# Conv/attention hybrid on one core: accumulator tiles swapped between the denominators' two sets, the second layer norm ahead of the last sums, and one bias product for four chunks

## The chip, the cores and the metric

The kernel runs on one core of a Trainium2 chip. The metric is the device time of one execution in microseconds, as the median of several executions. All operands that the change touches are float32.

## What is computed

The input x has four images of 128 channels by 64 x 64 positions, so each of the four batches is a 128 x 4096 matrix. Cut to its structure, the reference is:

```python
# layer 0: group norm, four-head attention over 4096 positions, projection
x = x + conv_attention(groupnorm(x))        # softmax(q k^T / sqrt(32)) v, 4 heads of 32
# layer 1
t = tokens(x)                               # (batch, 4096, 128)
t = t + mamba_fwd(ln(t)) + mamba_bwd(ln(t)) # "second layer norm" is this ln
t = t + moe(ln(t))                          # 8 experts, the two best of them weighted
# moe: gates g (8 numbers a token, 6 of them zero)
#   out[c] = sum_e g[e] * (x @ We[e])[c] + sum_e g[e] * be[e][c]
```

The last sum over the experts' biases is the "bias product" of this case: a matrix of 8 x 128 biases times 8 gates for every token.

## The kernel before

The program is written out by hand, engine by engine, with semaphores between them; the order of instructions in each engine's stream is the order of the source. A loop over four batches runs these stages:

- **Q, K, V** (about 25 us a batch): products of XH, the normalised input, with the weights.
- **Attention** (some 860 us a batch): eight query tiles t of 512 queries. In each, 32 key tiles kt: TensorE makes the scores (L585), ScalarE the exponentials into one of six slots of PR (L896), TensorE multiplies them with the values (L563). The softmax denominators are sums of all the exponentials. GpSimd adds 22 of the 32 key tiles into ACCP (L1144) and starts DMAs that add the other 10 into ACCD (L1133, L1136). The two sets of accumulators alternate with t: set 0 lies in AR at column 12291 and up, set 1 in XH. `denominators(t)` on TensorE (L571 to L576) sums ACCD and then ACCP over the partitions by products with ones, four heads side by side; VectorE inverts the result in four parts (`inverted`, L1366) and multiplies (`normalised`, L1373), TensorE projects (`project`, L554), VectorE adds the result to X (`residual`, L1378). For tiles 0 to 6 this lies inside the next tile. For the last tile, t = 7, whose accumulators are set 1, in XH, it lies in the next stage.
- **Second layer norm** (`to_tokens` to `step_inputs`, some 40 us a batch): eight groups of 512 positions. `to_tokens` (TensorE, L615) turns X, `tokens` (ScalarE, L908) copies it, `moments` (VectorE, L1409, L1412) takes mean and variance, `deviations` (ScalarE, L913) and `inverse` (VectorE, L1417, L1419) make the factors, `centred` (ScalarE, L922) writes the normalised group into TC, `to_columns` (TensorE, L625) turns it back, `columns` (ScalarE, L927) writes it over XH, and `step_inputs` (TensorE, L632) makes the step sizes. On TensorE, iteration t holds to_tokens(t), to_columns(t-2) and step_inputs(t-3). Since `columns` writes over set 1, `denominators(7)` stands ahead of to_columns(0), in iteration 2, and `project(7)` in iteration 4. VectorE has inverted(7) and normalised(7) in iteration 2 and residual(7) in iteration 4. to_tokens(7) needs the residual. TC lies in AR over what was set 0.
- **Scan** (`half`, some 415 us a batch): the two Mamba directions over 32 chunks of 128 tokens.
- **Third layer norm and router** (some 50 us a batch).
- **Experts** (some 90 us a batch): 32 chunks c of 128 tokens. `experts(c)` is two products of 512 columns (L802), each of two passes. `sums(c)` adds the bias product (L822) and the mixed experts, turned (L824), in one of two PSUM banks for each group of four chunks. `gates(g)` (L812) turns the gates of a group, ScalarE copies them into GTS (L1069). VectorE weighs four experts and adds the token (L1625), ScalarE the other four (L1077), GpSimd adds them up in three steps (L1205, L1207, L1212) into MIX. ScalarE stores each finished group (L1088). In TensorE's stream iteration c is experts(c+2), gates (when c mod 4 is 1), sums(c). In the first three batches ScalarE and VectorE also prepare the next batch there (L1082, L1272 and small ones).

Of the kernel before, what the change touches and what calls it, by code (L numbers as in the profile page):

```python
# [106 lines left out]
def hybrid_kernel(nc, x, consts, wqk_rows, wqkv, wproj, bproj, win, convw, convw_bc, convb, alog, dtb, dskip,  # L107
                  normw, wout, wrouter, brouter, wexp, bexp, out):
    with ExitStack() as ctx:
# [110 lines left out]
        MVC = QF[:, 704:768].rearrange("p (c k) -> p c k", c=NK)  # L220
        RSC = QF[:, 768:800]
        NSC = QF[:, 800:832]
        TC = [AR[:, 12291 + 512 * i:12803 + 512 * i].rearrange("p (c n) -> p c n", c=GROUP) for i in range(2)]

        def qf(i):
            return QF[:, 2048 + 256 * i:2304 + 256 * i]
# [235 lines left out]
        def _(pe):  # L462
# [22 lines left out]
            for b in range(B):  # L485
# [81 lines left out]
                def denominators(t):  # L567

                    pe.wait_ge(x1_done, b * NQ + t + 1)
                    pe.wait_ge(dma_added, 16 * ((b * NQ + t + 1) * NDMA))  # L570
                    for h in range(HEADS):  # L571
                        mm(PS[DH * h:DH * h + DH, 7, :], ONES[:, 0:DH], ACCD[t % 2][:, h, :], start=True, stop=False)
                    pe.wait_ge(pool_added, (b * NQ + t + 1) * NPOOL + 1)
                    for h in range(HEADS):
                        i = mm(PS[DH * h:DH * h + DH, 7, :], ONES[:, 0:DH], ACCP[t % 2][:, h, :], start=False, stop=True)
                    i.then_inc(den_ready, 1)  # L576

                def tile(t):
# [57 lines left out]
                for t in range(NQ + 3):  # L636
                    if t < NQ:
                        to_tokens(t)
                    if t == 2:
                        denominators(NQ - 1)  # L640
                    if 2 <= t < NQ + 2:
                        to_columns(t - 2)
                    if t == 4:
                        project(NQ - 1)
                    if t >= 3:
                        step_inputs(t - 3)
# [168 lines left out]
                def sums(c):  # L815

                    g, n = c // GROUP, c % GROUP
                    if n == 0:
                        pe.wait_ge(gates_copied, b * NG + g + 1)
                        if g >= 2:  # L820
                            pe.wait_ge(x_final, b * NG + g - 1)
                    mm(PS[:, 4 + g % 2, 128 * n:128 * n + 128], Be[:, :], GTS[g % 2][0:NE, 128 * n:128 * n + 128], start=True, stop=False)  # L822
                    pe.wait_ge(e3_mixed, (b * NK + c + 1) * 3)
                    mm(PS[:, 4 + g % 2, 128 * n:128 * n + 128], MIX[c % 2], IDENT, start=False, stop=True).then_inc(e3_summed, 1)  # L824

                experts(0)
                experts(1)
# [15 lines left out]
        def _(act):  # L843
# [14 lines left out]
            for b in range(B):  # L858
# [65 lines left out]
                def columns(t):  # L924

                    act.wait_ge(c_back, b * NQ + t + 1)
                    A(XH[:, 3 + t * QT:3 + t * QT + QT], PS[:, 2 + t % 2, :], ACT.Copy).then_inc(c_columns, 1)  # L927

                for t in range(NQ + 2):
                    if t < NQ:  # L930
                        tokens(t)
                    if 1 <= t <= NQ:
                        deviations(t - 1)
                    if t >= 2:
                        columns(t - 2)
                    if 1 <= t <= NQ:
                        centred(t - 1)
# [166 lines left out]
        def _(pool):  # L1104
# [15 lines left out]
            for b in range(B):  # L1120

                def tile(t):
                    g = b * NQ + 1 + t
                    wait_alone(pool, den_ready, g)
                    for kt in range(1, NK):
                        probs = PR[:, (t * NK + kt) % SLOTS, :, :]
                        if kt in DMA_TILES:
                            n, row = DMA_TILES.index(kt), probs.rearrange("p h q -> p (h q)")
                            wait_alone(pool, probs_ready, g * UNITS + HEADS * (kt + 1) + 2)
                            if n == 0:  # L1130
                                if t > 0:
                                    wait_alone(pool, dma_added, 16 * ((g - 1) * NDMA))
                                pool.dma_start(ACCD[t % 2].rearrange("p h q -> p (h q)"), row).then_inc(dma_added, 16)  # L1133
                            else:
                                wait_alone(pool, dma_added, 16 * ((g - 1) * NDMA + n))
                                pool.dma_start(ACCD[t % 2].rearrange("p h q -> p (h q)"), row, accum_op=ALU.add).then_inc(dma_added, 16)  # L1136
                        elif kt in POOL_TILES:
                            k = POOL_TILES.index(kt)
                            pool.wait_ge(probs_ready, g * UNITS + HEADS * (kt + 1) + 2)
                            if k == 1:  # L1140
                                g_.tensor_tensor(ACCP[t % 2], PR[:, (t * NK + POOL_TILES[0]) % SLOTS, :, :], probs, ALU.add).then_inc(pool_added, 2)
                            else:
                                pool.wait_ge(pool_added, (g - 1) * NPOOL + k + 1)
                                g_.tensor_tensor(ACCP[t % 2], ACCP[t % 2], probs, ALU.add).then_inc(pool_added, 1)  # L1144

                for t in range(NQ):
                    tile(t)
# [68 lines left out]
        def _(dve):  # L1216
# [81 lines left out]
            for b in range(B):  # L1298
# [123 lines left out]
                for t in range(NQ + 1):  # L1422
                    if t < NQ:
                        moments(t)
                    if t >= 1:
                        inverse(t - 1)
                    if t == 2:
                        for part in range(PARTS):
                            inverted(NQ - 1, part)
                        normalised(NQ - 1)  # L1430
                    if t == 4:
                        residual(NQ - 1)

                S = Steps(dve, c_dve, b, C_DVE)
# [243 lines left out]
```

## Time and profile before

| | us |
|---|---|
| median of 3 runs | 5971.35 (5968.53 to 5975.34) |
| the profiled execution, its own time | 5974.17 |
| its span, first to last instruction | 5972.1 |
| TensorE busy | 5545.2 (93%) |
| VectorE busy | 4693.9 (79%) |
| ScalarE busy | 4051.7 (68%) |
| GpSimd busy | 4008.2 (67%) |
| mean granted TensorE clock | 0.925 |

The busy shares are averages over stages of different kinds; a stage's own limit is read from the chain of waits and from the instructions in order of time. A float32 matmul of the program appears as two LDWEIGHTS (row PEld, the weight load) and two MATMUL records (row PE): it runs in two passes. A granted clock of 1.00 is TensorE's upper level (2.4 GHz), 0.50 its lower (1.2 GHz).

### The profile page before, as it was taken

What the parts mean: (1) busy time and instruction counts of PE and PEld (TensorE: products, weight loads), DVE (VectorE), ACT (ScalarE), POOL (GpSimd) and SP (SyncE); (2) the same over time, 40 slices, a digit from 0 to 9 for tenths busy, and PEclk for the clock granted to TensorE, in tenths of its full rate; (3) what the DMA queues carried; (4) which work ended last, traced back from release to release, by engine and by line L of the source; (5) the groups of instructions that cost most, each with busy time, mean ns of one, the idle gap of its engine ahead of it and who ended that gap; (6) DMA issues with size and microseconds to landing.
All of it is one profiled execution on the core that took longest, in us unless ns stands there. A gap on an engine that the chain in (4) does not pass through costs nothing.

```text
span 5972.1 us, 86193 instructions
## 1 busy us (share of the span) xinstructions
PE 5545.2 (93%) x28988; PEld 2458.5 (41%) x28988; DVE 4693.9 (79%) x10108; ACT 4051.7 (68%) x9148; POOL 4008.2 (67%) x2938
## 2 busy tenths in 40 slices
PE   5999998997899998899789999899978999989997
PEld 2222225664322222666432222266642222226664
DVE  7888846996788883699688888379968888827985
ACT  1788886664288788666438887866643878786664
POOL 1899995552199999455219999945532999984553
PEclk7999998997799999799779999989977999998997
DMA  2455551000155555000025555500002555540000
GB/s 60 103 117 112 114 113 37 1 1 1 47 113 114 114 111 119 23 1 1 1 58 116 113 115 109 113 16 1 1 1 69 119 112 115 110 99 2 1 1 15
DMA packets 80936, 386.56 MB, mean 65 GB/s; under 512 B 20328, under 2 KB 33520, under 8 KB 39024
## 3 DMA queue, kind: packets, MB, share of 16 engines
q0 software_dynamic: 46080, 335.56, 26.6%
q1 hardware_dynamic: 34416, 45.50, 2.9%
q8 instruction: 231, 3.78, 0.3%
q14 instruction: 209, 1.71, 0.1%
HBM read 10.86 MB, written 8.39 MB: 3 GB/s over the span
## 4 chain that ended last, share of the span: by engine, by line
PE 66%; DVE 17%; ACT 6%; POOL 4%; DMA 3%; issue 3%; SPq 0%; ACTq 0%; POOLq 0%; DVEq 0%
PE PS L563 15%; PE PS L585 14%; PE PS L540 13%; DVE SM L1332 4%; PE PS L802 4%; DVE AR L1459 3%; PE PS L671 2%; POOL XH L1144 2%; PE PS L704 2%; PE PS L725 2%; PE PS L706 2%; ACT AR L896 2%; PE PS L709 2%; PE PS L701 1%; ACT AR L960 1%
## 5 line engine op out<-in xcount | busy, mean ns | idle before, releaser
L896 ACT ACTIVATE AR<-PS,SM 128x512 f32<-128x512 f32 x4096 | 2486.9, 689 | 780.7 <-PE PS L585 746.8
L1325 DVE TENSOR_REDUCE SM<-PS 128x1 f32<-128x512 f32 x3584 | 2223.2, 681 | 344.6 <-PE PS L540 343.5
L1144 POOL TENSOR_TENSOR AR<-AR 128x2048 f32<-128x2048 f32 x320 | 1243.0, 3885 | 62.7 <-ACT AR L896 36.8
L1144 POOL TENSOR_TENSOR XH<-XH,AR 128x2048 f32<-128x2048 f32 x320 | 1241.6, 3880 | 56.9 <-ACT AR L896 30.9
L585 PE MATMUL PS<-QST,KST 98*128 98x512 f16 x3072 | 1136.2, 385 | 74.3 <-ACT AR L896 70.2
L563 PE MATMUL PS<-AR,XT 128*32 128x512 f32 x8192 | 1091.7, 605 | 16.2 <-ACT SM L881 14.8
L540 PE MATMUL PS<-KST,QST 96*128 96x512 f16 x2560 | 992.2, 389 | 11.3 <-DVE SM L1332 10.4
L1161 POOL TENSOR_SCALAR AR<-AR,ConvW 128x128 f32<-128x128 f32 x512 | 304.7, 608 | 664.7 <-ACT AR L958 512.7
L585 PEld LDWEIGHTS PS<-QST,KST 98*128 98x128 f16 x3072 | 288.0, 97 | 1073.8 <-ACT AR L896 882.4
L1459 DVE SCALAR_TENSOR_TENSOR AR<-PS,ConvW,AR 128x128 f32<-128x128 f32 x1536 | 420.2, 343 | 45.4 <-ACT AR L960 33.4
L955 ACT ACTIVATE AR<-PS 128x131 f32<-128x131 f32 x256 | 71.9, 281 | 519.9 <-PE PS L671 519.9
L585 PE MATMUL PS<-SM,KST 98*128 98x512 f16 x1024 | 391.0, 382 | 1.1 <-DMA SM<-MR 1.0
L540 PE MATMUL PS<-KST,SM 96*128 96x512 f16 x1024 | 390.3, 381 | 0.2
L540 PEld LDWEIGHTS PS<-KST,QST 96*128 96x128 f16 x2560 | 250.4, 98 | 316.3 <-DVE SM L1325 129.8
L1205 POOL TENSOR_TENSOR AR<-AR 128x256 f32<-128x256 f32 x128 | 92.9, 726 | 399.1 <-ACT AR L1077 399.1
L1133 POOL DMA_DIRECT2D AR<-AR x16 | 9.9, 617 | 483.6 <-ACT AR L896 482.9
L563 PEld LDWEIGHTS PS<-AR,XT 128*32 128x32 f32 x8192 | 161.9, 107 | 349.3 <-ACT AR L896 294.6
L977 ACT ACTIVATE AR<-PS,QS 128x128 f32<-128x128 f32 x1024 | 293.4, 383 | 6.6 <-PE PS L685 6.6
L704 PE MATMUL PS<-AR 128*128 128x64 f32 x2048 | 295.3, 268 | 0.0
L1332 DVE TENSOR_REDUCE SM<-PS 128x4 f32<-128x2048 f32 x128 | 282.0, 2283 | 5.0 <-PE PS L529 5.0
L704 PEld LDWEIGHTS PS<-AR 128*128 128x128 f32 x2048 | 281.4, 199 | 0.0
L529 PE MATMUL PS<-KST,QST 96*128 96x512 f16 x512 | 232.0, 607 | 47.7 <-DVE SM L1332 44.7
(239 smaller groups left out, 9019.2 us busy)
## 6 DMA issues: line engine op xcount, KB each, us to landing
AR<-AR POOLq DMA_DIRECT2D x160, 1024.0 KB, 7.0
XH<-AR POOLq DMA_DIRECT2D x160, 1024.0 KB, 7.0
KST<-AR SPq DMA_DIRECT2D x96, 128.0 KB, 2.4
QST<-QS SPq DMA_DIRECT2D x288, 32.0 KB, 1.9
X<-x SPq DMA_DIRECT2D x16, 512.0 KB, 7.2
out<-AR SPq DMA_DIRECT2D x4, 2048.0 KB, 6.3
SM<-QS SPq DMA_DIRECT2D x96, 32.0 KB, 1.9
QST<-MR SPq DMA_DIRECT2D x48, 4.0 KB, 1.7
```

The costliest lines, as they stand in the source:

```text
L540: mm(PS[:, c % NM, :], QST[t % 3][0:QROWS, h, 128 * qs:128 * qs + 128], KST[0:QROWS, h, kg * 512:kg * 512 + 512], start=True, stop=True).t ...
L563: i = mm(PS[DH * h:DH * h + DH, 6, :], XT[:, kt, DH * h:DH * h + DH], PR[:, slot, h, :], start=(kt == 0), stop=(kt == NK - 1))
L585: mm(PS[:, SCORES + (t * UNITS + u) % NS, :], KST[:, h, 128 * kt:128 * kt + 128], q[:, h, :], start=True, stop=True).then_inc(scores_ready, 1)
L704: mm(PS[:, 4 * d + 2, HP * h:HP * h + HP], LD[d][:, h, :], XDT[d][:, h, :], start=False, stop=(h % 2 == 1), skip_group_check=True)
L802: k = mm(PS[:, 2 * (c % 2) + e, :], XN[:, c, :], We[:, 4 * e:4 * e + 4, :].rearrange("p e n -> p (e n)"), start=True, stop=True)
L896: A(PR[:, (t * NK + kt) % SLOTS, h, :], PS[:, SCORES + (t * UNITS + u) % NS, :], ACT.Exp, scale=SC[:, 2:3]).then_inc(probs_ready, 1)
L977: k = A(LD[d][:, h, :], PS[:, 4 * d + 2, 128 * h:128 * h + 128], ACT.Exp, bias=NCS[:, d, c, h:h + 1])
L1144: g_.tensor_tensor(ACCP[t % 2], ACCP[t % 2], probs, ALU.add).then_inc(pool_added, 1)
L1161: g_.tensor_scalar(BP[d][:, k, :], XB[d][:, o:o + 128], ConvW[:, d, 2, k + 1:k + 2], None, ALU.mult).then_inc(bc_conv[d], 1)
L1325: v.tensor_reduce(MX[t % 2][:, h * 4 + qs, kg:kg + 1], PS[:, PLACE["max", t, n] % NM, :], AX.X, ALU.max).then_inc(wide_done, 1)
L1332: v.tensor_reduce(MX[0][:, hq, 4 * half:4 * half + 4], PS[:, 4 * (i % 2):4 * (i % 2) + 4, :], AX.X, ALU.max).then_inc(wide_done, 4)
L1459: S.did(v.scalar_tensor_tensor(out=U[d][:, f, :], in0=PS[:, 4 * d, 131 * f + o:131 * f + o + 128], scalar=ConvW[:, d, f, k:k + 1], in1=U[d ...
```

## The change

It has three parts.

1. The accumulators' sets are exchanged: tile t uses set (t + 1) mod 2, so the last tile's are set 0, in AR, and XH is free once tile 6's denominators are made. TC, which lay over set 0, moves to AR columns 8192 to 9215, inside slot 4 of PR.
2. In the second layer norm, `denominators(7)` goes from ahead of to_columns(0) in iteration 2 to behind to_columns(2) in iteration 4 and `project(7)` from iteration 4 to iteration 6; VectorE's part of both moves along. ScalarE gets one new wait ahead of the stage, on GpSimd having added key tile 26 of the last query tile (the last user of slot 4).
3. The bias product is made once for a group of four chunks, over 512 columns, where it was made for each chunk over 128. The mixed experts of each chunk are added onto it as before.

```diff
-        TC = [AR[:, 12291 + 512 * i:12803 + 512 * i].rearrange("p (c n) -> p c n", c=GROUP) for i in range(2)]
+        TC = [AR[:, 8192 + 512 * i:8704 + 512 * i].rearrange("p (c n) -> p c n", c=GROUP) for i in range(2)]
@@ denominators(t), TensorE (the same index change at the four uses in GpSimd's stream)
-                        mm(PS[DH * h:DH * h + DH, 7, :], ONES[:, 0:DH], ACCD[t % 2][:, h, :], start=True, stop=False)
+                        mm(PS[DH * h:DH * h + DH, 7, :], ONES[:, 0:DH], ACCD[(t + 1) % 2][:, h, :], start=True, stop=False)
...
@@ second layer norm, TensorE
-                    if t == 2:
-                        denominators(NQ - 1)
                     if 2 <= t < NQ + 2:
                         to_columns(t - 2)
                     if t == 4:
+                        denominators(NQ - 1)
+                    if t == 6:
                         project(NQ - 1)
@@ sums(c), TensorE
                     if n == 0:
                         pe.wait_ge(gates_copied, b * NG + g + 1)
                         if g >= 2:
                             pe.wait_ge(x_final, b * NG + g - 1)
-                    mm(PS[:, 4 + g % 2, 128 * n:128 * n + 128], Be[:, :], GTS[g % 2][0:NE, 128 * n:128 * n + 128], start=True, stop=False)
+                        mm(PS[:, 4 + g % 2, :], Be[:, :], GTS[g % 2][0:NE, :], start=True, stop=False, skip_group_check=True)
                     pe.wait_ge(e3_mixed, (b * NK + c + 1) * 3)
-                    mm(PS[:, 4 + g % 2, 128 * n:128 * n + 128], MIX[c % 2], IDENT, start=False, stop=True).then_inc(e3_summed, 1)
+                    mm(PS[:, 4 + g % 2, 128 * n:128 * n + 128], MIX[c % 2], IDENT, start=False, stop=True, skip_group_check=True).then_inc(e3_summed, 1)
@@ second layer norm, ScalarE
+                act.wait_ge(pool_added, (b * NQ + NQ - 1) * NPOOL + upto(POOL_TILES, 26) + 1)
                 for t in range(NQ + 2):
@@ second layer norm, VectorE
-                    if t == 2:
+                    if t == 4:
                         for part in range(PARTS):
                             inverted(NQ - 1, part)
                         normalised(NQ - 1)
-                    if t == 4:
+                    if t == 6:
                         residual(NQ - 1)
```

## Rows read from the trace of the kernel before

**Rows 1.** Page, part 4: the chain that ended last, by engine
```profile
PE 66%; DVE 17%; ACT 6%; POOL 4%; DMA 3%; issue 3%; SPq 0%; ACTq 0%; POOLq 0%; DVEq 0%
```
**Rows 2.** Chain of waits, experts stage of batch 0 (1451 to 1512 us), by line
```profile
by line: PE PS L802 64.8%; PE PS L824 16.3%; PE PS L822 15.8%; PE PS L812 3.6%
```
**Rows 3.** Busy time by stretch (PE, PEld, DVE, ACT, POOL, clock, DMA, GB/s)
```profile
1451.30:1512.20 60.90, 60.90 (x207) 29.23 (x206) 40.07 (x103) 36.17 (x112) 37.66 (x69) 1.00 0.00 1
915.00:959.00 44.00, 28.30 (x151) 22.45 (x148) 19.26 (x87) 26.43 (x59) 10.99 (x5) 0.65 0.11 21
```
**Rows 4.** Instructions in time (start, us, engine, line, tiles), experts stage, TensorE
```profile
1464.49 1.88 PE L802 MATMUL PS<-We,AR 128*128 128x512 f32 x4
1464.93 0.19 PEld L802 LDWEIGHTS PS<-We,AR 128*128 128x128 f32 x1 [0.24 <-issue]
1465.36 0.19 PEld L802 LDWEIGHTS PS<-We,AR 128*128 128x128 f32 x1 [0.24 <-issue]
...
1466.31 0.29 PEld L822 LDWEIGHTS PS<-AR,Be 8*128 8x128 f32 x2 [0.76 <-issue]
...
1466.72 0.49 PE L824 MATMUL PS<-K,AR 128*128 128x128 f32 x2
...
1467.05 1.88 PE L802 MATMUL PS<-We,AR 128*128 128x512 f32 x4
...
1470.89 0.09 PEld L812 LDWEIGHTS PS<-K,QS 128*8 128x8 f32 x1 [0.24 <-issue]
...
1471.32 0.60 PE L812 MATMUL PS<-K,QS 128*8 128x128 f32 x4
```
**Rows 5.** The same view, scan stage: 128-column passes behind one another
```profile
1292.20 0.71 PE L725 MATMUL PS<-Wout,SM 128*128 128x128 f32 x4
...
1292.75 0.39 PE L701 MATMUL PS<-Ddiag,AR 128*128 128x128 f32 x2
```
**Rows 6.** The same view, experts stage: a group's fourth chunk on ScalarE and GpSimd
```profile
1471.95 0.59 ACT L1069 ACTIVATE AR<-PS 8x512 f32<-8x512 f32 x1 [1.84 <-PE PS L812]
...
1474.95 0.46 POOL L1212 TENSOR_TENSOR AR<-AR 128x128 f32<-128x128 f32 x1
```
**Rows 7.** The same view, the experts stage's last chunk in batch 0
```profile
1528.39 0.58 PE L824 MATMUL PS<-K,AR 128*128 128x128 f32 x2 [1.30 <-POOL AR L1212]
```
**Rows 8.** The same view, second layer norm of batch 0, its first groups
```profile
905.16 8.06 POOL L1144 TENSOR_TENSOR XH<-XH,AR 128x2048 f32<-128x2048 f32 x2
...
913.76 12.01 POOL L1144 TENSOR_TENSOR XH<-XH,AR 128x2048 f32<-128x2048 f32 x3
...
915.77 1.09 ACT L908 ACTIVATE XT<-PS 128x512 f32<-128x512 f32 x2
...
921.87 1.65 ACT L922 ACTIVATE AR<-XT,QS 128x128 f32<-128x128 f32 x4 [3.40 <-DVE QS L1419]
...
925.83 1.93 PE L575 MATMUL PS<-XH,K 128*32 128x512 f32 x8 [4.34 <-POOL XH L1144]
...
927.69 1.11 PE L625 MATMUL PS<-K,AR 128*128 128x128 f32 x4
927.83 3.40 DVE L1366 RECIPROCAL PS<-PS 128x128 f32<-128x128 f32 x4 [2.04 <-PE PS L575]
...
931.26 0.69 DVE L1373 TENSOR_TENSOR SM<-SM,PS 128x512 f32<-128x512 f32 x1
...
931.93 1.71 PE L632 MATMUL PS<-Wdt,XH 128*128 128x8 f32 x8
```
**Rows 9.** The same view: a steady group (batch 0), the projection's group (batch 3)
```profile
943.97 0.87 DVE L1409 BATCH_NORM_STATS2 QS<-XT 128x6 f32<-128x128 f32 x4 [2.19 <-ACT XT L908]
...
947.82 0.87 DVE L1409 BATCH_NORM_STATS2 QS<-XT 128x6 f32<-128x128 f32 x4 [2.20 <-ACT XT L908]
...
5367.99 0.87 DVE L1409 BATCH_NORM_STATS2 QS<-XT 128x6 f32<-128x128 f32 x4 [2.20 <-ACT XT L908]
...
5373.48 0.87 DVE L1409 BATCH_NORM_STATS2 QS<-XT 128x6 f32<-128x128 f32 x4 [2.33 <-ACT XT L908]
```

More of the change, by code:

```diff
@@ L571, in denominators @@
                     for h in range(HEADS):
[L572 removed]
+                        mm(PS[DH * h:DH * h + DH, 7, :], ONES[:, 0:DH], ACCD[(t + 1) % 2][:, h, :], start=True, stop=False)
                     pe.wait_ge(pool_added, (b * NQ + t + 1) * NPOOL + 1)
                     for h in range(HEADS):
[L575 removed]
+                        i = mm(PS[DH * h:DH * h + DH, 7, :], ONES[:, 0:DH], ACCP[(t + 1) % 2][:, h, :], start=False, stop=True)
                     i.then_inc(den_ready, 1)
@@ L1132, in tile @@
                                     wait_alone(pool, dma_added, 16 * ((g - 1) * NDMA))
-                                pool.dma_start(ACCD[t % 2].rearrange("p h q -> p (h q)"), row).then_inc(dma_added, 16)
+                                pool.dma_start(ACCD[(t + 1) % 2].rearrange("p h q -> p (h q)"), row).then_inc(dma_added, 16)
                             else:
                                 wait_alone(pool, dma_added, 16 * ((g - 1) * NDMA + n))
-                                pool.dma_start(ACCD[t % 2].rearrange("p h q -> p (h q)"), row, accum_op=ALU.add).then_inc(dma_added, 16)
+                                pool.dma_start(ACCD[(t + 1) % 2].rearrange("p h q -> p (h q)"), row, accum_op=ALU.add).then_inc(dma_added, 16)
                         elif kt in POOL_TILES:
@@ L1140, in tile @@
                             if k == 1:
-                                g_.tensor_tensor(ACCP[t % 2], PR[:, (t * NK + POOL_TILES[0]) % SLOTS, :, :], probs, ALU.add).then_inc(pool_added, 2)
+                                g_.tensor_tensor(ACCP[(t + 1) % 2], PR[:, (t * NK + POOL_TILES[0]) % SLOTS, :, :], probs, ALU.add).then_inc(pool_added, 2)
                             else:
                                 pool.wait_ge(pool_added, (g - 1) * NPOOL + k + 1)
-                                g_.tensor_tensor(ACCP[t % 2], ACCP[t % 2], probs, ALU.add).then_inc(pool_added, 1)
+                                g_.tensor_tensor(ACCP[(t + 1) % 2], ACCP[(t + 1) % 2], probs, ALU.add).then_inc(pool_added, 1)
                 for t in range(NQ):
```

## The prediction

> **What bounds the kernel now.** First the chain that ended last, by engine: TensorE holds 66% of it, more than all others together [rows 1], so time is to be won where TensorE is the chain, and an edit elsewhere pays only where its stage's chain is something else. The change touches two stages, so I read each by itself. In the experts stage the chain is nothing but TensorE: the experts' products, the turned mix, the bias product at 15.8%, and the gates [rows 2]; TensorE is busy for all of the 60.9 us, VectorE for 40, ScalarE for 36, GpSimd for 38, and the granted clock is 1.00, the upper level [rows 3]. Each microsecond taken from TensorE there shortens the span until another engine takes over. In the second layer norm TensorE is busy for 28 of 44 us at a mean granted clock of 0.65 [rows 3]; the instructions in order of time show a handing round between ScalarE, VectorE and TensorE, with two long stalls.
>
> **Part 3 of the change, the bias product.** Read one chunk on TensorE [rows 4]. The four passes of the experts' products start 0.43 us apart (1464.93 to 1465.36), their weight loads lying inside the pass before. They start at 1464.49, so their streaming ends at 1464.49 + 4 x 0.43 = 1466.21. The bias' weight load starts at 1466.31, the mix's product at 1466.72, the next experts' at 1467.05: 2.55 us a chunk, of which 0.83 is bias and mix. A 128-column pass of float32 behind another of the same kind takes 0.11: four passes and one load from 1292.20 to 1292.75 [rows 5]. Four such passes would be 0.44; the missing 0.39 lies around the bias' 8-row weights, about 0.2 ahead of the bias and 0.2 behind it (a gap of 0.10 and a load of 0.10 that no pass covers). The load of the gates' 128-row product, by contrast, starts at 1470.89, 0.43 before its product at 1471.32, so inside the experts' last pass [rows 4]. I take it that a change between 8 and 128 rows is what keeps the load from running ahead.
>
> A chunk without a bias product is then 1.72 + 2 x 0.11 = 1.94 us, 0.61 less. The first chunk of a group keeps both gaps, and its two bias passes stream 512 columns, 0.43 each in place of 0.11: 2 x 0.32 = 0.64 more, 3.19 us. The last three biases of a batch (chunks 29 to 31) are no gain: TensorE waits 1.30 us there for GpSimd's last mix [rows 7], a chain that starts with the last experts' product and keeps its length. On the chain are chunks 0 to 28: 21 lose 0.61 (12.8 us) and 8 gain 0.64 (5.1 us). 7.7 us a batch, 30.8 for four. The bounds are a load that is not hidden (rival B) and nothing below it, since the passes' streaming is fixed by their columns.
>
> Does another engine take over? A group of four falls from 3 x 2.55 + 2.98 = 10.63 to 10.63 - 3 x 0.61 + 0.64 = 9.44 us, by the busy times above VectorE needs 40/60.9 x 10.63 = 7.0 of it, GpSimd 6.6, ScalarE 6.3. The nearest thing is a group's fourth chunk, whose mix comes late because ScalarE first copies the gates: from the gates' product at 1471.32 to the end of L1212 at 1474.95 + 0.46 = 1475.41 are 4.09 us [rows 4, 6]. After the change TensorE asks for it 0.43 (gates) + 0.22 (mix) + 1.94 + 1.72 = 4.31 after that product. 0.2 us are left, which I count as enough.
>
> **Parts 1 and 2, the second layer norm.** The exchange of the sets costs nothing: the same adds on the same engines, and the set only says where GpSimd's 4.0 us adds (8.06 for two [rows 8]) are written. ScalarE's new wait, with the whole stage queued behind it, is for key tile 26. Its add is the first of the two at 905.16, done by about 909.2, while ScalarE's first copy of the stage starts at 915.77 [rows 8]: 6.6 us of cover, and nothing if that is gone but GpSimd's lag.
>
> The gain: GpSimd's last three adds end at 913.76 + 12.01 = 925.77, the denominators' second half runs from 925.83, and to_columns(0) starts at 927.69, though its input was ready at 921.87 + 1.65 = 923.52. After the change it starts there: 4.1 us earlier, and the later groups follow [rows 8].
>
> What it gives back: a steady group takes 3.85 us (943.97 to 947.82) [rows 9], a ring of copy, moments, inverse and centring with TensorE just keeping up at its lower level. Iteration 4 now holds the denominators. Call T the start of to_columns(2); the next moments would start at T + 4.3 (one group, and 0.46 from the copy). TensorE at the lower level: to_columns 0.9, then two halves of 1.86 (925.83 to 927.69), so the result is there at T + 4.7; then VectorE, which must do the inversion (3.40) and the product (0.69) ahead of the next moments [rows 8]: T + 8.8. That is 4.5 late, less the 0.4 us that the same VectorE work costs before: 4.1. At the upper level to_columns and the halves halve, and it is about 2.3 us less. Meanwhile TensorE does step_inputs (1.71) and to_tokens(5), T + 7.4 at the lower level, so both stand within a microsecond of each other. The projection's group costs now 5.49 in place of 3.85 (5367.99 to 5373.48) [rows 9]; in iteration 6 it meets the same neighbours, and the residual stands right ahead of to_tokens(7). I take 0.5 us more, between -1 and +1.5. Sum a batch: -4.1 + 4.1 + 0.5 = +0.5, or -1.8 at the upper level. For four: +2, between -7 and +6. The stage is at 0.65 of the clock, 0.3 above the lower level alone [rows 3], so I take the lower level's value.
>
> **Sum.** -30.8 + 2.0 = -28.8 us. From the profiled execution (5974.17; its span is 5972.1) that is 5945.4; this execution lies 2.8 above the median of the runs, so 5971.35 - 28.8 = 5942.6, say 5943.
>
> **Rivals.**
> B: the load is not pulled ahead of the mix's product, because that product carries a wait on GpSimd. For it: the mix is the one product whose load starts late in every chunk. Against it: the gates' product carries a wait as well and its load is hidden [rows 4]. Then a plain chunk is 2.15, saves 0.40, and a batch saves 21 x 0.40 - 5.1 = 3.3: 13.2 us, 5960. The Trainium skill's page "TensorE: Matmul & The Clock Gate" (Part 3, the mechanism) says that a weight load overlaps a running matmul only where it uses another group of rows. By that rule the mix's load, of all 128 rows, would lie open behind the experts' product, and the time would be this rival's; the rows of the gates' load contradict it here.
> C: the mix becomes the limit of the experts stage. It decides once the fourth chunk's chain is over 0.2 us longer than counted. Each of 7 groups a batch would then wait about 0.3 us: 28 x 0.3 = 8 us less gain, 5951.
> D: the denominators' 16 passes make TensorE dense enough in iteration 4 that it gets its upper level in the norm stage. Then that part gives -1.8 to -2.5 a batch in place of +0.5: 5933.
> E, slower: TensorE's clock in the experts stage. Before, it has the upper level from 1451 us on [rows 3]. If the changed rhythm (short chunks, a long one) brought it down, each 10 us of the stage at the lower level would cost 5. From 6 us lost a batch less than 0.2% is gained, from 7.2 on it is a loss, and from 10.2 us a batch (20 us of the stage at the lower level) it is one that can be measured: 5984. Against it: TensorE stays busy without a gap [rows 3]. The page named above says (Part 1) that idleness lowers the clock; it gives no reason for a fall in a stage without idle time.
>
> **How the numbers follow.** The forecast's own case has 0.62, between 5937 and 5949; B 0.08, C 0.14, D 0.12, E 0.04. From 5932 to 5955 the forecast, C and D lie inside, and what is left out is B and E. A measurement of this kernel can tell 0.2%, 12 us, from no change. Faster by more than that: the forecast, C, D and a little of B, 0.90; within: the most of B and a little of E, 0.07; slower: 0.03.
>
> **What would show it.** In the experts stage: starts of L802 1.94, 2.37, 1.94 and 3.19 us apart in place of 2.55, 2.98, 2.55 and 2.55; 64 records of L822 in place of 256; the weight load of L824 inside the last pass of L802 for three chunks of four; each batch's stage 7.7 us shorter. If the plain chunk is 2.15, B is right; if L824 waits for L1212 in each group, C. In the norm: L625 starts within 0.1 us of the end of the first L922; the moments (L1409) of the sixth group come 7 to 8 us after those of the fifth, those of the eighth some 5.5 after the seventh; no wait of L908 on GpSimd; the stage's end within 1 us of where it was. The prediction is wrong if the stages between the two change, or if the norm ends over 2 us earlier or later.

## The result, and the profile after

The changed kernel takes 5930.18 us (median of 3 runs, 5924.16 to 5932.23) where the kernel before took 5971.35. The ratio is 0.9928, with a 95% interval of 0.9906 to 0.9951. That is 41.2 us less, where 28.8 were forecast; the time lies just below the range. The profiled execution took 5924.16 us, its span 5922.1.

The page, parts 1 and 4, answers to [rows 1]. TensorE is busy for 62 us less and holds 71% of the chain.

```profile
PE 5483.3 (93%) x28796; PEld 2419.9 (41%) x28796; DVE 4696.8 (79%) x10108; ACT 4048.4 (68%) x9148; POOL 4007.0 (68%) x2938
...
PE 71%; DVE 14%; ACT 5%; DMA 4%; POOL 3%; issue 3%; SPq 0%; ACTq 0%; POOLq 0%; DVEq 0%
```

Chain of waits, experts stage of batch 0 (1449.04 to 1512.91 us). It answers to [rows 2]: the bias product L822 went from 15.8% to 11.5% of a shorter stage, and no other engine entered. Below it the chain's pieces (start, length, what) around the first chunk of a group, whose bias passes L822 take 1.05 us: 3.18 us from L802 to L802.

```profile
by line: PE PS L802 72.7%; PE PS L824 11.7%; PE PS L822 11.5%; PE PS L812 4.1%; PE PS L479 0.2%
...
1453.09 1.72 PE PS L802 x4
1454.80 1.05 PE PS L822 x2
1455.86 0.42 PE PS L824 x2
1456.27 1.72 PE PS L802 x4
```

Busy time by stretch (columns as in [rows 3]): the experts stage from the fifth chunk to the last, and the second layer norm of batch 0. TensorE is still without a gap at the upper level; VectorE needs 47 of 63.9 us.

```profile
1449.04:1512.91 63.87, 63.87 (x204) 29.52 (x203) 46.95 (x124) 42.45 (x133) 43.72 (x82) 1.00 0.00 1
914.34:958.83 44.49, 28.73 (x147) 23.57 (x148) 19.11 (x86) 26.71 (x59) 10.85 (x5) 0.64 0.11 21
```

Instructions in order of time, experts stage (the added wait moved every line behind L928 by 1: L1212 is now L1213, L1069 is L1070). These answer to [rows 4, 6].

```profile
1465.56 1.88 PE L802 MATMUL PS<-We,AR 128*128 128x512 f32 x4
1467.28 0.60 PE L812 MATMUL PS<-K,QS 128*8 128x128 f32 x4
...
1467.94 1.88 PE L802 MATMUL PS<-We,AR 128*128 128x512 f32 x4
...
1469.23 0.19 PEld L824 LDWEIGHTS PS<-K,AR 128*128 128x128 f32 x1 [0.24 <-issue]
1469.66 0.38 PE L824 MATMUL PS<-K,AR 128*128 128x128 f32 x2
1469.88 1.88 PE L802 MATMUL PS<-We,AR 128*128 128x512 f32 x4
1470.92 0.46 POOL L1213 TENSOR_TENSOR AR<-AR 128x128 f32<-128x128 f32 x1
...
1471.43 0.36 PEld L824 LDWEIGHTS PS<-K,AR 128*128 128x128 f32 x2 [0.50 <-POOL AR L1213]
1471.60 0.38 PE L824 MATMUL PS<-K,AR 128*128 128x128 f32 x2
1471.82 1.88 PE L802 MATMUL PS<-We,AR 128*128 128x512 f32 x4
```

Read the starts of L802: 1465.56, 1467.94, 1469.88, 1471.82, so 2.38, 1.94, 1.94 us apart. The mix's weight load at 1469.23 lies inside the last expert pass, 0.43 ahead of its product. The fourth chunk's mix is done at 1470.92 + 0.46 = 1471.38 and its product starts at 1471.60, 0.22 us later. But the mix is the product's weights, so it is the load that waits for it: it starts at 1471.43, 0.17 ahead of its product in place of 0.43. The shortest lead of a load without loss in these traces is 0.11 (experiment 5), so some 0.06 us were left, an estimate from these two rows.

VectorE and TensorE in the second layer norm of batch 0, which answer to [rows 8]:

```profile
921.07 1.65 ACT L922 ACTIVATE AR<-XT,QS 128x128 f32<-128x128 f32 x4 [3.35 <-DVE QS L1420]
...
922.77 1.11 PE L625 MATMUL PS<-K,AR 128*128 128x128 f32 x4 [6.38 <-ACT AR L922]
...
931.03 0.87 DVE L1410 BATCH_NORM_STATS2 QS<-XT 128x6 f32<-128x128 f32 x4 [2.19 <-ACT XT L908]
...
931.62 1.86 PE L572 MATMUL PS<-AR,K 128*32 128x512 f32 x8
...
933.30 1.03 PE L575 MATMUL PS<-AR,K 128*32 128x512 f32 x8
...
934.41 3.40 DVE L1367 RECIPROCAL PS<-PS 128x128 f32<-128x128 f32 x4 [1.72 <-PE PS L575]
...
938.45 0.87 DVE L1410 BATCH_NORM_STATS2 QS<-XT 128x6 f32<-128x128 f32 x4
...
942.30 0.87 DVE L1410 BATCH_NORM_STATS2 QS<-XT 128x6 f32<-128x128 f32 x4 [2.19 <-ACT XT L908]
...
947.78 0.87 DVE L1410 BATCH_NORM_STATS2 QS<-XT 128x6 f32<-128x128 f32 x4 [2.33 <-ACT XT L908]
```

L625 starts 0.05 us after the first L922 ends. The sixth group's moments come 7.42 us after the fifth's (931.03 to 938.45), the eighth's 5.48 after the seventh's. Over the twelve stages of three traces of the changed kernel the sixth group's step is 7.20 to 8.34 us, 7.87 in the mean, and six of the twelve are 8.33 or 8.34.

**Where the time went.** The stages are cut at starts and ends of TensorE's lines (the first L500, the first L529, the end of the last L563, of the last L632, of the last L725, the first L802). Each value is the sum over four batches, in us. "Before" is the mean of four traces of the old program, "after" of three of the new one; in three of these seven, ScalarE was held up in one stage (experiments 3 and 4), and that time is taken off. (By these cuts the stages of the kernel before are 24, 841, 44, 429, 42 and 99 us a batch in the order of the program; the lengths in its description are rougher.)

| | before | after | difference | forecast |
|---|---|---|---|---|
| experts | 397.0 | 365.8 | -31.3 | -30.8 |
| second layer norm | 175.5 | 177.8 | +2.3 | +2.0 |
| scan | 1714.5 | 1708.8 | -5.7 | 0 |
| Q, K, V | 94.2 | 90.8 | -3.4 | 0 |
| attention | 3363.1 | 3360.1 | -3.0 | 0 |
| third layer norm | 169.4 | 169.4 | 0.0 | 0 |

The sum is -41.1. Both terms of the forecast are met in the mean; the missing 12 us lie in three stages whose code is the same. The two profiled executions by themselves lie further apart (spans 50.0 us): the experts stage gave 37.3 there, 6.1 of it in the first four chunks, which took 22.4 to 23.0 us in batches 0 to 2 of the kernel before and 20.6 in its batch 3 and in all four of the changed one. In the mean of the traces these first chunks take 87.0 us over four batches in both kernels. Two kinds of stretch can be named in the unchanged stages. First the kernel before, busy time by stretch, at the end of batch 0's experts and the start of batch 1's Q, K, V (1528.8), and the scan's head in batch 3:

```profile
1528.80:1532.10 3.30, 3.30 (x5) 1.32 (x5) 0.60 (x1) 1.28 (x2) 0.00 (x0) 0.51 0.57 238
...
5404.00:5433.80 29.80, 27.80 (x90) 17.74 (x90) 15.06 (x47) 10.80 (x36) 10.09 (x17) 0.51 0.01 2
```

The same two places in the changed kernel:

```profile
1518.70:1522.00 3.30, 3.30 (x16) 2.06 (x15) 1.16 (x2) 2.33 (x4) 0.00 (x0) 1.00 0.59 233
...
5367.50:5384.00 16.50, 15.10 (x47) 9.36 (x47) 8.55 (x25) 5.52 (x19) 4.88 (x8) 0.50 0.01 2
5384.00:5395.00 11.00, 11.00 (x67) 7.71 (x67) 9.47 (x28) 7.48 (x27) 7.27 (x12) 0.99 0.01 2
```

In the kernel before, TensorE starts Q, K, V at its lower level in each of the batches 1 to 3 (0.51 in the row), and the stage takes 23.2 to 23.5 us; in the changed one it starts at 1.00 and takes 21.8. The clock is all of this difference: in all 42 Q, K, V stages of batches 1 to 3 in the 14 traces, the time is 21.8 us and 0.49 us more for each microsecond at the lower level, within 0.02. The scan's head in batch 3 stayed at the lower level for 29.8 us before and for 16.5 after, and that scan took 432.73 where the other three took 426.3 to 427.2.

The attention's 3.0 us are of another kind. Most of them (2.5) lie in the eighth query tile: 3.6 us less in batches 2 and 3, 0.2 less in batch 1 and 1.3 more in batch 0. ScalarE waits there for a DMA that reads the slot it will write. The last wait in the attention of batch 2, first before and then after:

```profile
3867.51 2.42 ACT L896 ACTIVATE AR<-PS,SM 128x512 f32<-128x512 f32 x4 [2.50 <-DMA XH<-AR]
...
3842.99 2.42 ACT L896 ACTIVATE AR<-PS,SM 128x512 f32<-128x512 f32 x4 [0.36 <-DMA AR<-AR]
```

That wait is 2.4 to 2.7 us in all four traces of the old program and 0.4 in two of three of the changed one; in the third ScalarE waits 2.8 us for a DMA a few microseconds earlier.

### The profile page after: what moved, and what is told of

Same layout as the page of the kernel before. It is cut to its first block, busy times and chain, and to the rows that moved or that the text cites. A ratio compares the mean times of both kernels' runs of the same rounds, so it can differ in the third digit from the quotient of the medians.

```text
span 5922.1 us, 85813 instructions
## 1 busy us (share of the span) xinstructions
PE 5483.3 (93%) x28796; PEld 2419.9 (41%) x28796; DVE 4696.8 (79%) x10108; ACT 4048.4 (68%) x9148; POOL 4007.0 (68%) x2938
## 4 chain that ended last, share of the span: by engine, by line
PE 71%; DVE 14%; ACT 5%; DMA 4%; POOL 3%; issue 3%; SPq 0%; ACTq 0%; POOLq 0%; DVEq 0%
PE PS L563 14%; PE PS L585 14%; PE PS L540 13%; DVE SM L1333 4%; PE PS L802 4%; PE PS L671 3%; PE PS L704 3%; PE PS L725 2%; PE PS L706 2%; PE PS L709 2%; PE PS L701 2%; DVE AR L1460 2%; ACT AR L896 2%; POOL AR L1145 1%; PE PS L694 1%
## 5 line engine op out<-in xcount | busy, mean ns | idle before, releaser
L563 PE MATMUL PS<-AR,XT 128*32 128x512 f32 x8192 | 1091.0, 604 | 16.2 <-ACT SM L881 14.8
L563 PEld LDWEIGHTS PS<-AR,XT 128*32 128x32 f32 x8192 | 161.9, 107 | 348.7 <-ACT AR L896 294.0
L529 PE MATMUL PS<-KST,QST 96*128 96x512 f16 x512 | 231.8, 607 | 47.9 <-DVE SM L1333 44.9
```

The source lines that it names most:

```text
L563: i = mm(PS[DH * h:DH * h + DH, 6, :], XT[:, kt, DH * h:DH * h + DH], PR[:, slot, h, :], start=(kt == 0), stop=(kt == NK - 1))
```

## The experiments

Three theories stood at the start. All agree on the two edited stages. They differ on the other 12 us, and all three were about TensorE's clock. P: the places of TensorE's lower level are other ones in each execution, so the excess averages out. Q: they follow from what the old experts stage does on TensorE, so part 3 alone brings it. R: their pattern stands still against the kernel's start, so any displacement changes it. The medians of the kernel before in the three sets of runs were 5973.10, 5971.26 and 5972.17 (15 runs each), and differences below are against the one of the same set.

**1. The kernel before, again.** No edit.

> The kernel before, unchanged, once more, for its trace. In the first trace TensorE was at its lower level in the first few us of Q, K, V in batches 1 to 3 (23.2 to 23.5 us a batch, against 21.8 in the changed kernel), and in the experts stage's first chunks it rose late in batches 0 to 2 (22.4 to 23.0 us up to the fifth chunk, against 20.6). Theory P (it is how the stages happen to fall against the clock's own rhythm in one execution): this trace shows other batches with these stretches, or none, though the program is the same. Theory Q (it follows from the work of the old experts stage): the same stretches in the same batches, within 0.3 us.

5973.84. The same batches show the same stretches, with the same lengths:

```profile
1528.50:1531.80 3.30, 3.30 (x6) 1.27 (x5) 0.66 (x1) 1.28 (x2) 0.00 (x0) 0.51 0.57 238
5403.60:5433.40 29.80, 27.85 (x89) 17.79 (x89) 15.12 (x46) 10.73 (x36) 10.00 (x17) 0.50 0.01 2
```

By P other batches should have them. Q and R both allow it.

**2. Each part alone, and the changed kernel again.** bias_only is the kernel before with part 3 of the change; norm_only is it with parts 1 and 2; after_again is the changed kernel without an edit.

```diff
 bias_only: the kernel before, and
-                    mm(PS[:, 4 + g % 2, 128 * n:128 * n + 128], Be[:, :], GTS[g % 2][0:NE, 128 * n:128 * n + 128], start=True, stop=False)
+                        mm(PS[:, 4 + g % 2, :], Be[:, :], GTS[g % 2][0:NE, :], start=True, stop=False, skip_group_check=True)
 ... (and skip_group_check=True at the mix's product)
 norm_only: the changed kernel, with these lines the other way
```

> The kernel before with part 3 alone (one bias product for four chunks). My theory: each batch's experts stage from the fifth chunk to the last is 63.9 us in place of 71.6, 31 us in all, and the time falls by 31 us where the clock does the same as before: 5940. If the vanished lower stretches belong to this part (theory Q), 10 us more, 5930, and the norm stage is as before. Rival: part 3 alone gives less than 31 because part 1 and 2 gave some of it: above 5945.

> The kernel before with parts 1 and 2 alone (sets exchanged, denominators, projection and VectorE's part moved), bias product as before. My theory: a loss of 0.5 us a batch plus or minus 1, 5973, with the norm stage 0.3 to 1.4 us a batch longer. Rival: these parts bring the part of the gain that the sum missed: 5959 or less.

> The changed kernel once more, with more rounds. 5930 within 5 us. Theory P: the first chunks' 20.6 us and Q, K, V's 21.8 us are not in every batch of this trace. Theory Q: they are, in all.

| | median | difference | ratio | 95% interval |
|---|---|---|---|---|
| bias_only | 5935.67 | -37.4 | 0.9936 | 0.9922 to 0.9949 |
| norm_only | 5961.78 | -11.3 | 0.9983 | 0.9974 to 0.9992 |
| after_again | 5931.75 | -41.4 | 0.9930 | 0.9917 to 0.9942 |

In bias_only the stretch from the fifth to the 31st chunk is 30.7 us shorter over four batches, the changed kernel's 30.95 nearly. In norm_only it has its old length, and the norm stage takes 173.9 us, little under what six traces of the old order show (174.5 to 177.8). Yet the median fell by 11.3, and the interval (-15.5 to -4.8) excludes zero. So the moved denominators bring a gain that their stage doesn't hold; in the trace it lies in the scan (5.2 us under the mean of the old program), the experts' first four chunks (2.3), the norm stage (1.6) and Q, K, V (1.1). bias_only's interval (-46.6 to -30.5) just reaches its stage's -30.8, so that an excess isn't shown there. The parts' gains add up to 48.7, not to 41.4, but with intervals of 5 to 8 us to each side of all three, that the parts don't add up isn't shown. Q as the whole account falls with norm_only, whose experts stage is the old one.

**3. Only a displacement, before.** Two idle ScalarE copies at the head of batch 0's third layer norm; that stage is 1.7 us longer in the trace.

```diff
+                if b == 0:
+                    A(XH[:, 3:1155], K9[:, :, :].rearrange("p k n -> p (k n)"), ACT.Copy)
+                    A(XH[:, 1155:1667], K9[:, 0:4, :].rearrange("p k n -> p (k n)"), ACT.Copy)
                 A(RY.rearrange("p d c -> p (d c)"), SSQ.rearrange("p d c -> p (d c)"), ACT.Sqrt, bias=EPS[:, 0:1], scale=1.0 / DI).then_inc(e_act, 1)
```

> The kernel before with two idle copies on ScalarE, 1664 columns in all, about 1.9 us, on the path at the head of the third layer norm of batch 0 alone. Nothing else changes, but all that follows starts 1.9 us later against the clock's own rhythm. Theory P (the rhythm meets each execution somewhere else, so a shift averages out): the median is 1.9 us above the kernel before. Theory R (the rhythm stands still against the kernel's start, and the order of parts 1 and 2 gained its 11 us by shifting stages against it): the median moves by something else, as much as 10 us down.

5968.45 (11 runs), 2.8 less in place of 1.7 more; ratio 0.9994 [0.9986, 1.0003]. The interval just reaches +1.7, so the median alone settles nothing. In the trace the long scan is no longer batch 3's (now 426.74) but batch 0's (433.06), and that one lies ahead of the inserted copies: the edit can't have caused it. So executions of the same instructions do differ in these stretches, and the two equal traces of experiment 1 were no proof against P.

**4. The displacement again, twice as long before, and in the changed kernel.** The same lines as in 3, twice (3.3 us in the trace) or once in the changed kernel.

> The kernel before with twice the displacement, 3.4 us of idle ScalarE work at the head of the first batch's third layer norm. Theory P: 5971.5 + 3.4 = 5975 us, and all later stages as before on average. Theory R: a displacement alone can take time out of the later stages; with 1.7 us the median fell by 2.8 instead of rising, and a second value below 5971 would bear that out.

> The changed kernel with 1.7 us of idle ScalarE work at the head of the first batch's third layer norm. Stages that hold no fall of TensorE's clock keep their length. Theory P (the places of the lower level average out over executions): 5931.5 + 1.7 = 5933 us. Theory R (the clock's pattern stands still against the kernel's start, and a displacement alone decides how many stretches fall on TensorE's dense stages): anything from 5925 to 5940 but not 5933, with the difference in the QKV stages (1.6 us each) and the scans' heads (5 us each).

shift2_before: 5973.62, +1.5 where 3.3 were added; 1.0004 [0.9995, 1.0012]. shift_after: 5938.43; 0.9943 [0.9929, 0.9956], -33.7, so some 7 us above the changed kernel where 1.7 were added. In the first, batch 1's Q, K, V took 21.79, with the old experts stage, as batch 2's did in norm_only; in the second, batch 1's took 23.46, where the changed kernel's took 21.79. The stretches move, but by experiment 3 they can do so without a displacement, and the intervals of both kernels hold P's value. So R isn't shown.

**5. Is it the change between 8 and 128 rows that opens the weight loads?** The bias weights are padded with zero rows to 128, and the gates are read with all 128 rows; in rows128_each for one product a chunk as before, in rows128_one for the changed kernel's one product a group. The other 120 rows multiply zeros.

```diff
-        Be = sb("Be", [NE, 128])
+        Be = sb("Be", [128, 128])
 ...
 rows128_each:
-   Be[:, :], GTS[g % 2][0:NE, 128 * n:128 * n + 128]
+   Be[:, :], GTS[g % 2][:, 128 * n:128 * n + 128]
 rows128_one:
-   Be[:, :], GTS[g % 2][0:NE, :]
+   Be[:, :], GTS[g % 2][:, :]
```

> The kernel before (bias product for each chunk) with the bias' weights padded from 8 to 128 rows with zeros, the gates' tile used with all its rows. The same columns, the same number of products. My theory of the step between 8 and 128 rows: both open weight loads are covered, a chunk falls from 2.55 to 2.16 us; the stage from the fifth chunk to the last from 71.6 to 61.1, less what VectorE's two extra reductions hold up; 42 us in all, 5931. Rival (a load waits because of the semaphore in the mix's product, or because the bias starts a sum): the chunk stays at 2.55 or falls by 0.2 only, 5973 or 5952.

> The changed kernel with the bias' weights padded to 128 rows: one product for four chunks, and no change of rows. A group's first chunk falls from 3.19 to 2.80, the others stay: 7 x 0.39 = 2.7 us a batch from the fifth chunk on, 61.1, and 0.4 or a little more in the first four: 12 us less than the changed kernel, 5919. Rival (rows don't matter once the bias is rare): 5931.

rows128_each: 5920.43, 0.9912 [0.9898, 0.9925], 50.8 less. rows128_one: 5923.08, 0.9917 [0.9903, 0.9930], 48.2 less. Instructions in order of time, experts stage of rows128_each:

```profile
1467.79 0.19 PEld L822 LDWEIGHTS PS<-AR,Be 128*128 128x128 f32 x1 [0.24 <-issue]
1468.22 0.38 PE L822 MATMUL PS<-AR,Be 128*128 128x128 f32 x2
...
1468.33 0.30 PEld L824 LDWEIGHTS PS<-K,AR 128*128 128x128 f32 x2
...
1468.44 0.39 PE L824 MATMUL PS<-K,AR 128*128 128x128 f32 x2
...
1468.66 1.88 PE L802 MATMUL PS<-We,AR 128*128 128x512 f32 x4
```

The bias' load now starts 0.43 us ahead of its product, inside the last expert pass, and the mix's 0.11 ahead of its own; in [rows 4] the bias' load began with no pass over it and the product behind it waited. A chunk is 2.16 us, 0.39 less than 2.55, with no product less than before. From the fifth chunk to the 31st a batch takes 61.16 us, with one product a group 61.13, against 71.60 before and 63.87 in the changed kernel. The row counts are shown to be the cause: the semaphores, the number of products and the start of the sum are as before. Where between 8 and 128 rows the step lies wasn't run. Padding alone is worth more than merging alone, and merging on top of it brings only 0.03 us a batch: the first chunk's 512 columns (2.80) cost what the other three save (3 x 0.22).

**6. The inversions' burst.** split_spread is the changed kernel with the half of denominators(7) that sums ACCD left ahead of to_columns(0), the half that sums ACCP in iteration 3, and the four inversions two and two in iterations 4 and 5. spread_only has the second edit alone.

```diff
 TensorE, split_spread only (the two halves are functions of their own)
+                    if t == 2:
+                        denominators_dma(NQ - 1)
                     if 2 <= t < NQ + 2:
                         to_columns(t - 2)
-                    if t == 4:
-                        denominators(NQ - 1)
+                    if t == 3:
+                        denominators_pool(NQ - 1)
 VectorE, both
-                    if t == 4:
-                        for part in range(PARTS):
+                    if t in (4, 5):
+                        for part in (2 * t - 8, 2 * t - 7):
                             inverted(NQ - 1, part)
+                    if t == 5:
                         normalised(NQ - 1)
```

> The changed kernel with the norm stage's last sums taken apart: the half of ACCD stays ahead of to_columns(0), where TensorE is idle, the half of ACCP goes behind to_columns(1) in iteration 3, and VectorE inverts two parts each in iterations 4 and 5, the product in 5. If the moved work is late because TensorE and VectorE have it in one piece, as the prediction has it (4.1 us a batch at the lower level), the sixth group's moments come 4.5 to 6 us after the fifth's, not 7 to 8, and the norm stage is 2 to 3 us shorter a batch: 10 us in all, 5921. Rival (the ring is held up by TensorE as a whole, which has as much to do as before): less than 1 us a batch, 5929.

> The changed kernel with VectorE's inversions alone spread (two in iteration 4, two in iteration 5); TensorE's order stays, with both halves of the denominators behind to_columns(2). If the loss of the sixth group is VectorE's burst of 3.4 us, then the norm stage gets 1.7 us a batch shorter, 7 us for four, and the time is about 5924, as with the whole spread. If it is TensorE's two halves (3.7 us at the lower level) that hold up the group, the stage stays within 1 us a batch and the time is about 5931.

split_spread: 5924.57, 0.9920 [0.9907, 0.9934]; spread_only: 5927.87, 0.9927 [0.9914, 0.9939]. The norm stage took 170.0 and 169.2 us over four batches, against 177.0 to 179.0 in three traces of the changed kernel: some 8 us in both, where split_spread was to give 10. VectorE in spread_only, batch 0:

```profile
932.31 0.87 DVE L1410 BATCH_NORM_STATS2 QS<-XT 128x6 f32<-128x128 f32 x4 [2.20 <-ACT XT L908]
...
935.55 1.78 DVE L1367 RECIPROCAL PS<-PS 128x128 f32<-128x128 f32 x2 [1.58 <-PE PS L575]
937.62 0.87 DVE L1410 BATCH_NORM_STATS2 QS<-XT 128x6 f32<-128x128 f32 x4 [0.29 <-ACT XT L908]
...
939.19 1.77 DVE L1367 RECIPROCAL PS<-PS 128x128 f32<-128x128 f32 x2
941.60 0.86 DVE L1410 BATCH_NORM_STATS2 QS<-XT 128x6 f32<-128x128 f32 x4
```

The sixth group comes 5.31 us after the fifth (7.42 in the changed kernel) and the seventh 3.98 after that (3.85). Over four batches the sixth group's step is 5.24 to 6.30, 5.71 in the mean, against 7.87: of the 4.0 us by which it was late, 2.2 are gone and 1.9 are left, and the second pair costs 0.1. So VectorE's burst was about half of the delay. In what is left VectorE no longer holds the ring: in the row of 937.62 it waits for ScalarE's copy, and TensorE has turned that group behind its two halves. In split_spread, with TensorE's halves apart as well, the delay stands a group earlier (the fifth group's step is 5.94) and is as large, 2.1 us, so that taking them apart gains nothing that shows in the stage. spread_only's whole time fell by only 3 us against the two medians of the changed kernel (5930.18 and 5931.75), with one scan of 433.54 in the trace: again what the clock does elsewhere is as large as the edit.

**7. Both improvements.** split_spread with rows128_one.

> The changed kernel with both improvements at once: bias weights and gates of 128 rows in the group's one bias product, and the last tile's denominators taken apart (the half that sums the DMA's adds ahead of to_columns(0), the half that sums GpSimd's adds in iteration 3, the inversions two and two in iterations 4 and 5). By the stages' own sums: the experts stage saves 0.39 us for each of 28 groups (10.9 us) on the changed kernel, the norm stage 8 us. From 5931 us that is 5912; if the places of TensorE's lower level move the time by up to 5 us, 5907 to 5917. If the two savings do not add up, as with the two parts of the change, it stays nearer to 5920.

5913.54 (5907.22 to 5918.24), ratio 0.9903 [0.9890, 0.9917]: 58.6 us less than the kernel before and some 17 less than the changed one. Its experts stage, by stretch:

```profile
1447.20:1508.33 61.13, 61.13 (x203) 30.72 (x202) 46.58 (x123) 42.18 (x133) 43.52 (x81) 1.00 0.00 1
```

The norm stage takes 169.5 us over four batches. Both savings are there in full (8 us, and 4 x 2.74 = 11.0), and the time is the expected 5912 within 2 us.

**All runs against their own stages.** For each kernel: the difference of the medians, less what its edited stages show in the trace. The experts stage is counted from the fifth chunk on here, since the first four differ by 5 us between two traces of the changed kernel; for the norm stage, which varies by 2 to 3 us between traces of one order, the mean of the traces of its order is taken. The figures hold within 0.3 us.

| | difference | edited stages | rest |
|---|---|---|---|
| the changed kernel | -41.2 | -29.8 | -11.4 |
| norm_only | -11.3 | +1.5 | -12.8 |
| bias_only | -37.4 | -30.8 | -6.6 |
| rows128_each | -50.8 | -41.8 | -9.0 |
| rows128_one | -48.2 | -39.9 | -8.3 |
| split_spread | -46.7 | -36.7 | -10.0 |
| spread_only | -44.3 | -38.1 | -6.2 |
| spread_norm_rows128 | -58.6 | -47.8 | -10.8 |
| shift_after | -33.7 | -28.1 | -5.6 |
| shift_before | -2.8 | +1.7 | -4.5 |
| shift2_before | +1.5 | +3.3 | -1.8 |

The rest is negative in every row, from -2 to -13. For the two displacements of the kernel before, whose intervals are some 10 us wide, it can't be told from nothing; for norm_only (11 runs) and the changed kernel's repetition (5 runs, -49.6 to -34.6 against -29.8) it can. The first three runs of the changed kernel reach from -56.1 to -29.3, which just holds -29.8.

For the kernels with 128 rows the rest is in part the edit's own, in the first four chunks. rows128_each's first four chunks take 79.6 us over four batches, against 87.0 in the mean of the old program; its whole experts stage is 348.0 us, 49.0 less, and only 1.8 of the 50.8 are left for all other stages. For rows128_one the same count leaves 4.7. Some 3.7 of the 7.4 us in the first chunks are the edit's, an estimate from batch 3, where 20.64 and 19.72 us were taken with 10.2 and 9.8 us at the lower level; the others go with the clock (40.9 us at the lower level in these chunks, 54.7 in the mean of the old program).

## Why the prediction was wrong, point by point

**The step that failed** is the sum: it took every stage outside the two edited ones at no change. They gave 12.1 us: scan -5.7, Q, K, V -3.4, attention -3.0. The text even named it as what would make it wrong ("if the stages between the two change") and set no price on it, and the range's lower end, 5932, came from the norm stage alone. The size could have been read from the trace of before: it had one scan that took 432.73 us where its three equals took 426.3 to 427.2, and three Q, K, V stages that each started at the lower level; 5.9 + 3 x 1.6 = 10.7 us were at stake on work that nobody had to touch (1.6: the 3.3 us at the lower level ahead of Q, K, V take half that time at the upper). That gives the size and not the sign: nothing in that trace says that a stage will start at the upper level after the edit. For the attention's 3.0 us, a wait for DMAs, it gives nothing.

**Why there, is only partly known.** Counting batches 1 to 3, Q, K, V starts at the lower level in 13 of 15 where each chunk has its 8-row bias product (the kernel before twice, both displacements, norm_only), and in 5 of 18 where a group has one. So the experts stage ahead has a part in it, as theory Q says. But norm_only and shift2_before each lost one such stretch with the old experts stage, and rows128_each has none of three where kernels with one 128-row product have five of six, so neither the number of products nor the length of the stage orders them. The long scan's head came in 4 of 16 batches of the old program's traces and in 0 of 12 of the changed kernel's, in 0 of 12 of norm_only, bias_only and rows128_one, and again in 5 of the 16 of split_spread, spread_only, spread_norm_rows128 and rows128_each; these are too few to tell from chance. P, as the whole account, falls by the excess of norm_only and of after_again, which is there in medians of 11 and of 5 runs. What decides how often a program's dense stages meet the lower level stays open: none of the three theories orders all runs. The attention is another matter, and there part 3 has an effect that the theories on the clock don't name. Its batches 1 to 3 take 2519.8 to 2522.5 us in the six traces of programs with a bias product for each chunk (rows128_each too) and 2513.7 to 2518.9 in the eight with one for a group; the two sets don't overlap. Batch 0, which lies ahead of any bias product, doesn't tell them apart (840.7 to 843.0 and 840.9 to 844.4). So the number of bias products in the experts stage ahead seems to bear on when the next batches' DMAs land; how it does is open.

**Part 3 was right in every size.** Steps of 2.38, 1.94, 1.94 and 3.19 us against 2.37, 1.94, 1.94 and 3.19; only their order was told wrongly, since the long step stands right ahead of the one with the gates. 7.74 us a batch against 7.7; 64 records of L822; the bound from [rows 5] for a pass without a gap held. The reason given, a change between 8 and 128 rows, was argued from one contrast in [rows 4] and is now shown by experiment 5. The fourth chunk's mix came 0.22 us ahead of its product against the 0.2 counted, but the count left out that the weight load waits for the mix: only some 0.06 of it was to spare.

**Parts 1 and 2** came out at +2.3 us for four batches against +2.0, and that close only with luck. Means over four batches, read from the starts of the moments: the fifth group comes 3.4 us earlier (forecast 4.1, read from batch 0; 4.2 and 3.9 in batches 0 and 1, 2.8 and 2.7 in 2 and 3), the sixth is 4.0 late (forecast 4.5, of which 0.4 were spent before too), and the projection's group costs 5.1 in both orders (forecast 0.5 more). -3.4 + 4.0 + 0.0 is near -4.1 + 4.1 + 0.5 because two misses offset each other. The price of iteration 4 was right at the lower level: six of twelve groups came after 8.33 or 8.34 us, 4.5 late, and the batch shown above after 7.42, because the second half of the sums ran at the upper level there (L575 took 1.03 us at 933.30, 1.93 in [rows 8]). Experiment 6 shows what the sum couldn't: about half of the delay was the four inversions in one piece.

**The rivals.** B: excluded, the plain chunk is 1.94 and not 2.15, and a load whose product waits for GpSimd starts 0.43 ahead. The Trainium skill's page "TensorE: Matmul & The Clock Gate" (Part 3, the mechanism) would have had the load open; the trace contradicts it. Part 2 of that page of the Trainium skill (Step-by-step) lets a load also run ahead into a background weight buffer, and says that the row count doesn't matter to a load's time. The traces agree with the first for weights of 128 rows behind 128 rows, and with the second for the load itself (0.18 us with 8 rows, 0.19 with 128), but not for whether it is hidden: 0.39 us a chunk hung on the row count. C: excluded, the fourth chunk's product starts without a gap in every group of batch 0 (steps of 1.94), though with only some 0.06 us to spare. D: TensorE reached the upper level within iteration 4 in the batch shown (the 1.03 us above), yet the stage's mean clock was 0.64 against 0.65, and the stage gained nothing over the forecast. The time of D, 5933, was near the measured one for another reason. E: excluded, 1.00 throughout the dense part of the experts stage.

## What to carry to other kernels

Where TensorE is dense in float32, keep the row count of neighbouring products equal, with zero rows if need be: here the padding from 8 to 128 rows cost nothing in the products' time and saved the open load on both sides; merging small products was the second-best cure. Before you move a long piece on an engine that is part of a ring, cut it into pieces near the ring's idle time (3.40 us in one piece, with the sums ahead of it, delayed a group by 4.0; in two pieces both together cost 2.0). And before you add up a forecast, compare equal stages of the old trace (here four batches of the same work): what they differ by, through the granted clock, is a term of its own, and it belongs into the range. When an equal stage changes its length, look also at which waits for DMAs it holds: not all of it is the clock.

## What the runs showed of the hardware that was not expected

A weight load of 8 rows next to products of 128 rows doesn't run ahead, and the next load of 128 rows doesn't either: 0.39 us a chunk around a product whose own two passes take 0.22. Much the same idle time ahead of a dense stage is answered with a short or a long stretch at the clock's lower level: at the scan's head TensorE was busy for 5.95 of 11.1 us in batch 0 of the kernel before and for 6.25 of 11.5 in batch 3, and then had the lower level for some 16 and for 29.8 us. The kernel before, by stretch:

```profile
958.90:970.00 11.10, 5.95 (x32) 5.17 (x32) 7.78 (x25) 9.13 (x22) 4.93 (x8) 0.81 0.05 12
970.00:987.00 17.00, 15.24 (x49) 9.52 (x50) 8.78 (x26) 5.66 (x19) 4.95 (x9) 0.53 0.53 128
```

And an edit that leaves a stage's instructions as they are can shorten it: 12 us of 5971 here, beside the 29 that the edit brought in its own stages; part of it is the clock, and part waits of ScalarE for DMAs.
